# Attention values through the output weights in two steps instead of one, on eight cores

**Profile.** One profiled execution on the slowest core, in us unless ns is written; L12 is line 12 of the kernel. 1 busy time (PEld: TensorE's weight loads), 2 busy tenths in 40 slices (PEclk: granted clock), 3 DMA queues, 4 the chain that ended last, 5 costly groups with the idle time before them and its releaser, 6 DMA issues.

```text
span 106.6 us, 1978 instructions; the slowest of 8 cores (104.5 to 106.6 us)
## 1 busy us (share of the span) xinstructions
PE 95.7 (90%) x618; PEld 66.8 (63%) x618; DVE 76.2 (71%) x256; ACT 57.4 (54%) x165; POOL 39.2 (37%) x53
## 2 busy tenths in 40 slices
PE   6989999989999999899799989989799989988951
PEld 2347355745557648698566564958678768655830
DVE  0322497579997998689999999873557756888462
ACT  0420012148873999474654769996386574353250
POOL 5310000224989531402058988799221100220000
PEclk9997699999999999999999999999999999999996
DMA  1989999995000000000000000000000000000001
GB/s 46 134 257 320 302 265 274 304 321 223 9 0 0 9 0 0 0 0 0 0 0 6 0 0 3 0 3 6 1 0 0 0 0 6 0 0 0 0 0 49
DMA packets 2826, 6.76 MB, mean 63 GB/s; under 512 B 353, under 2 KB 1661, under 8 KB 2561
## 3 DMA queue, kind: packets, MB, share of 16 engines
q1 hardware_dynamic: 2076, 5.78, 18.8%
q10 hardware_dynamic: 741, 0.87, 3.2%
HBM read 6.52 MB, written 0.13 MB: 62 GB/s over the span
## 4 chain that ended last, share of the span: by engine, by line
PE 45%; DVE 30%; POOL 7%; issue 6%; ACT 5%; DMA 3%; DVEq 0%; POOLq 0%
PE bank L1532 7%; PE bank L1716 5%; DVE t_cos L883 4%; DVE t_sin L884 3%; POOL rnorm L659 3%; DMA x<-x_in 3%; PE bank L1565 3%; DVE smax L896 2%; DVE ssq L870 2%; PE bank L1556 2%; POOL kn L669 2%; PE bank L1452 2%; PE bank L1522 2%; POOL rstd L653 2%; PE bank L1542 2%
## 5 line engine op out<-in xcount | busy, mean ns | idle before, releaser
L653 POOL TENSOR_TENSOR rstd<-vareps,minus_half 128x1 f32<-128x1 f32 x10 | 5.5, 552 | 40.0 <-DVE vareps L717 40.0
L659 POOL TENSOR_TENSOR rnorm<-ssqc,minus_half 128x8 f32<-128x8 f32 x8 | 13.1, 1643 | 7.0 <-DVE ssqc L872 7.0
L1166 ACT ACTIVATE prob<-bank,nmax,rnorm 128x128 f32<-128x128 f32 x32 | 14.3, 486 | 0.9 <-DVE nmax L903 0.9
L1452 PE MATMUL bank<-wqk_weights,yT 128*128 128x512 f32 x16 | 8.3, 611 | 1.0 <-ACT yT L1136 1.0
L1532 PE MATMUL bank<-vx,probT 128*128 128x128 f32 x64 | 8.1, 279 | 0.4 <-DVE probT L967 0.4
L675 POOL TENSOR_TENSOR prob<-prob,rinv 128x512 f32<-128x512 f32 x6 | 6.2, 1041 | 6.0 <-DVE rinv L913 5.9
L1307 PE MATMUL bank<-zeros 128*128 128x512 bf16 x14 | 7.3, 521 | 1.0 <-DVE zeros L1103 1.0
L1522 PE MATMUL bank<-head_wvo,yT 128*128 128x512 f32 x16 | 8.1, 599 | 0.0
L1532 PEld LDWEIGHTS bank<-vx,probT 128*128 128x128 f32 x64 | 7.5, 191 | 0.9 <-issue 0.6
L1166 ACT ACTIVATION_READ_ACCUMULATOR prob<-bank,nmax,rnorm 128x1 f32 x32 | 7.4, 232 | 0.0
L1141 ACT ACTIVATE sq<-bank 128x512 f32<-128x512 f32 x8 | 4.8, 599 | 4.6 <-PE bank L1452 4.6
(11 more groups left out here) (275 smaller groups left out, 231.9 us busy)
## 6 DMA issues: line engine op xcount, KB each, us to landing
wqk_weights<-weights_in SPq DMA_DIRECT2D x1, 1536.0 KB, 19.6
wvT_weights<-weights_in SPq DMA_DIRECT2D x1, 1024.0 KB, 11.3
tap_w<-rows_in SPq DMA_DIRECT2D x1, 768.0 KB, 12.3
w_weights<-weights_in SPq DMA_DIRECT2D x1, 682.0 KB, 15.0
wqk_weights<-weights_in SPq DMA_DIRECT2D x1, 512.0 KB, 8.2
q<-weights_in SPq DMA_DIRECT2D x2, 256.0 KB, 11.5
cst<-constants_in ACTq DMA_DIRECT2D x1, 320.0 KB, 6.7
cst<-constants_in ACTq DMA_DIRECT2D x1, 256.5 KB, 5.8
```

Source lines behind the costliest of these rows:

```text
L653: pool.tensor_tensor(rstd[:, a:b], vareps[:, a:b], minus_half[:, 0:b - a], ALU.pow).then_inc(rstd_ready.sem, 1)
L659: pool.tensor_tensor(rnorm[:, b, heads], ssqc[:, b, heads, 0], minus_half[:, :], ALU.pow).then_inc(rnorm_ready.sem, 1)
L1166: last = act.activation(prob[:, b, s, h, :], banks.of("sim", l, b, s)[:, h * 128:h * 128 + 128], ACT.Exp, bias=nmax[:, b, n:n + 1], scale= ...
L1452: pe.matmul(banks.of(*unit)[:, :], yT[:, b, :], wqk[l][:, n * INNER:(n + 1) * INNER], start=True, stop=True).then_inc(*banks.fills(*unit))
```

**Starting point.**

| | before |
|---|---|
| time, median of 3 runs | 108.71 us |
| the profiled execution's own time | 108.41 us |
| its span (slowest core, core 5) | 106.6 us |
| spans of all cores | 104.5 to 106.6 us |
| PE busy | 95.7 us (90%), 618 matmuls |
| PE weight loads | 66.8 us |
| DVE busy | 76.2 us (71%) |
| ACT busy | 57.4 us (54%) |
| POOL busy | 39.2 us (37%) |
| chain that ended last | PE 45%, DVE 30%, POOL 7%, issue 6%, ACT 5%, DMA 3% |

**Reference program.**

```python
def _layer(x, wqkv, qs, ksc, wo, lg, lb, w1, b1, w2, b2):
    h = shift_token(x)                 # features 64: come from the token before
    q, k, v = jnp.split(h @ wqkv, 3, axis=-1)          # 3 x 512
    q, k, v = (to_heads(q), to_heads(k), to_heads(v))  # 8 heads of 64
    q, k = rotary_xpos(l2norm(q) * qs, l2norm(k) * ksc)
    o = local_attention(q, k, v)       # softmax(q k') v in windows of 64
    o = o.transpose(0, 2, 1, 3).reshape(b, n, INNER)
    x = x + o @ wo                     # 512 -> 128
    h = shift_token(x)
    ...                                # layer norm, w1, gate, w2
    return x + h @ w2 + b2
```

**Change tried.** The weights are laid out so that each layer's values are projected as they are (`wv`, 512 columns, heads 0, 2, 4, 6, 1, 3, 5, 7). The probabilities are turned as the exponentials leave them, the first two heads of a half before the last two are there. `av` multiplies them with the values (64 columns a head) into one bank for each half; VectorE divides by the sums as it copies that out (`out_rows`); `oT` turns the result, and `wo` multiplies it with the output weights. `vo`, `nm` and the second projection are gone. The two halves of a token's features stand in the other order in `y1`, so that the second layer's `yT` needs one transpose in place of two matmuls. `ORDER` and `ON_VECTOR` are new throughout, with 20 `warm` steps in place of 14.

```diff
@@ order of the steps (the layers' part)
-    small coef warm.9 agg.0 warm.10 norm.0 vo.0 agg.1 yT.0.0 mask.0.1 magnitudes pk.0.0 norm.1 ss.0.0.1 pq.0.0 add.0.0.1
-    yT.0.1 vo.1 rot.0.0.1 pk.0.1 rot.0.0.0 rot.0.1.1 pv.0.0.0 kn.0.0 pq.0.1 tq.0.0 ss.0.1.1 tk.0.0 kn.0.1 pv.0.1.0
-    mask.0.0 ss.0.0.0 add.0.1.1 rot.0.1.0 scores.0.0 tq.0.1 ss.0.1.0 tk.0.1 sm.0.0.0 sm.0.0.1 pv.0.0.1 scores.0.1
-    sm.0.1.0 nm.0.0.0 sm.0.1.1 vg nm.0.0.1 mask.1.0 pv.0.1.1 pT.0.0.0 pT.0.0.1 nm.0.1.0 nm.0.1.1 wo.0.0 hm.0.0 pT.0.1.0
...
+    warm.9 agg.0 norm.0 warm.10 warm.11 agg.1 tables mask.0.1 norm.1 yT.0.0 warm.12 pk.0.0 ss.0.0.1 yT.0.1 rot.0.0.1
+    pq.0.0 rot.0.0.0 pk.0.1 add.0.0.1 mask.0.0 pv.0.0 kn.0.0 pq.0.1 tq.0.0 tk.0.0 rot.0.1.1 pv.0.1 ss.0.1.1 ss.0.0.0
+    rot.0.1.0 add.0.1.1 kn.0.1 scores.0.0 tq.0.1 sm.0.0.0 ss.0.1.0 sm.0.0.1 warm.13 tk.0.1 vg ri.0.0.0 magnitudes
+    scores.0.1 pT.0.0.0 sm.0.1.0 pT.0.0.1 sm.0.1.1 ri.0.0.1 av.0.0.0 av.0.0.1 ri.0.1.0 pT.0.1.0 rounding oT.0.0.0
+    oT.0.0.1 pT.0.1.1 wo.0.0 ri.0.1.1 av.0.1.0 hs.0.0 hm.0.0 tap.2 tap.1 av.0.1.1 xn.0.0 taps oT.0.1.0 ks oT.0.1.1
...
@@ GpSimd
-            def normalised(l, b, s):
-                pool.wait_ge(*rinv_ready.after(l, b, s))
-                pool.tensor_tensor(prob[:, b, s, :, :], prob[:, b, s, :, :],
-                                   rinv[:, b, HALF * s:HALF * s + HALF].unsqueeze(2).to_broadcast([128, HALF, 128]),
-                                   ALU.mult).then_inc(prob_ready.sem, 1)
@@ VectorE
+            def outputs_normalised(l, b, s):
+                dve.wait_ge(*rinv_ready.after(l, b, s))
+                dve.wait_ge(*banks.full("av", l, b, s))
+                dve.tensor_tensor(per_head(out_rows[:, b, s, :, :].rearrange("p q c -> p (q c)")), per_head(banks.of("av", l, b, s)[:, 0:256]),
+                                  rinv[:, b, HALF * s:HALF * s + HALF].unsqueeze(2).to_broadcast([128, HALF, DH]),
+                                  ALU.mult).then_inc(*banks.frees("av", l, b, s))
-            def normalised(l, b, s):
...
-                for h in range(HALF):
-                    n = HALF * s + h
-                    last = dve.tensor_scalar(prob[:, b, s, h, :], prob[:, b, s, h, :], rinv[:, b, n:n + 1], None, ALU.mult)
-                last.then_inc(vector_prob_ready.sem, 1)
@@ ScalarE, the exponentials
+                    if h == 1:
+                        last.then_inc(first_exp_ready.sem, 1)
                 last.then_inc(*banks.frees("sim", l, b, s))
@@ ScalarE (VectorE has the same as a copy)
+            def outputs_turned(l, b, s):
+                act.wait_ge(*banks.full("oT", l, b, s))
+                act.activation(out_turned[:, b, s, :, :].rearrange("p q i -> p (q i)"), banks.of("oT", l, b, s)[:, 0:256],
+                               ACT.Copy).then_inc(*banks.frees("oT", l, b, s))
@@ TensorE
-                    pe.matmul(u[0:64], y1[:, l - 1, b, 0:DHALF], ident, start=True, stop=False, skip_group_check=True)
-                    pe.matmul(u[64:128], y1[:, l - 1, b, D:D + DHALF], ident, start=True, stop=False, skip_group_check=True)
+                    pe.matmul(u, unshifted(l - 1, b), ident, start=True, stop=False, is_transpose=True, skip_group_check=True)
...
             def weights_turned(l, b, s):
                 pe.wait_ge(*banks.idle("pT", l, b, s))
-                ready = vector_prob_ready if ("nm", l, b, s) in ON_VECTOR else prob_ready
-                pe.wait_ge(*ready.after(l, b, s))
                 for h in range(HALF):
+                    if h % 2 == 0:
+                        pe.wait_ge(*(banks.taken("sim", l, b, s) if h else first_exp_ready.after(l, b, s)))
                     last = pe.transpose(banks.of("pT", l, b, s)[:, h * 128:h * 128 + 128], prob[:, b, s, h, :], ident)
...
-            def values_to_output(l):
...
-                for a in range(HALF):
-                    for g in range(2):
-                        rows = slice(64 * g, 64 * g + 64)
-                        last = pe.matmul(banks.of("vo", l, g)[:, a * 128:a * 128 + 128], wvT[rows, l, a, :], wo[rows, l, a, :],
-                                         start=True, stop=True)
...
-            def values(l, b, g):
...
-                pe.matmul(banks.of("pv", l, b, g)[:, :], yT[:, b, :], head_wvo[:, l, g, :], start=True, stop=True).then_inc(
-                    *banks.fills("pv", l, b, g))
+            def values(l, b):
...
+                pe.matmul(banks.of("pv", l, b)[:, :], yT[:, b, :], wv[:, l, :], start=True, stop=True).then_inc(
+                    *banks.fills("pv", l, b))
+
+            def heads_out(l, b, s):
+                pe.wait_ge(*banks.idle("av", l, b, s))
+                pe.wait_ge(*banks.taken("pv", l, b))
+                pe.wait_ge(*banks.taken("pT", l, b, s))
+                for a in range(HALF):
+                    last = pe.matmul(banks.of("av", l, b, s)[:, a * DH:a * DH + DH], probT[:, b, s, a, :], v[:, b, s, a, :],
+                                     start=True, stop=True)
+                last.then_inc(*banks.fills("av", l, b, s))
+
+            def outputs_turned(l, b, s):
+                pe.wait_ge(*banks.idle("oT", l, b, s))
+                pe.wait_ge(*banks.taken("av", l, b, s))
+                for q in range(2):
+                    last = pe.transpose(banks.of("oT", l, b, s)[:, q * 128:q * 128 + 128], out_rows[:, b, s, q, :], ident)
+                last.then_inc(*banks.fills("oT", l, b, s))
 
             def weighted(l, b):
...
                 for s in range(2):
-                    pe.wait_ge(*banks.taken("pv", l, b, s))
-                    pe.wait_ge(*banks.taken("pT", l, b, s))
-                    for a in range(HALF):
-                        last = pe.matmul(banks.of("wo", l, b)[:, 0:128], probT[:, b, s, a, :], vx[:, b, s, a, :],
-                                         start=(s == 0 and a == 0), stop=(s == 1 and a == HALF - 1))
+                    pe.wait_ge(*banks.taken("oT", l, b, s))
+                    for q in range(2):
+                        last = pe.matmul(banks.of("wo", l, b)[:, 0:128], out_turned[:, b, s, q, :], wo[:, l, 2 * s + q, :],
+                                         start=(s == 0 and q == 0), stop=(s == 1 and q == 1))
```

More of the change, by code:

```diff
@@ L119 @@
 WEIGHT_AT, ROW_AT = places(WEIGHTS), places(ROWS)
+AS_LAID = np.r_[64:128, 0:64]
+EVEN_FIRST = (0, 2, 4, 6, 1, 3, 5, 7)
 def weight_array(i):
@@ L133, in weight_array @@
     put("corr_bv", 0, i["L0_xattn_bv"][:, None])
-    put("lngb", 0, i["L0_ffn_ln_g"].T)
-    put("lngb", LAYERS, i["L0_ffn_ln_b"].T)
+    put("lngb", 0, i["L0_ffn_ln_g"].T[AS_LAID])
+    put("lngb", LAYERS, i["L0_ffn_ln_b"].T[AS_LAID])
     for l in range(LAYERS):
@@ L198 @@
[L198 to L206, removed]
+    warm.0 warm.1 warm.2 sst warm.3 sxn warm.4 warm.5 stx sct sb spk spq warm.6 wvo warm.7 sco vhat small wt warm.8 coef
@@ new lines @@
+    oT.1.1.1 wo.1.1 hm.1.1 hT.1.0 kw xn.1.1 hs.1.1 gu.1.0.0 gu.1.0.1 gu.1.0.2 qw hT.1.1 down.1.0 z_moments.0 gu.1.1.0 vr
+    gu.1.1.1 gu.1.1.2 zn.0 down.1.1 z_moments.1 zT.0 hb.1.1 s1.0 s2.0 hb.0.1 vc.0 zn.1 p1.0 zT.1 p1T.0 p2.0 s1.1 a.0
+    s2.1 p1.1 p2.1 mix.0 vc.1 a.1 hb.0.0 quant.0 p1T.1 tap.0 warm.15 warm.16 mix.1 hb.1.0 quant.1 am.0.0 am.0.1 warm.17
+    hq.0.0 dT.0 h.0.0 h.0.1 dT.1 h.1.0 h.1.1 hq.0.1 am.1.0 hqT.0.0 hqT.0.1 ldr warm.18 warm.19 hqT.1.0 am.1.1 hq.1.0
+    hq.1.1 hqT.1.1 ffn.0 ffn.1
@@ L233, in keys_of, with in_pairs @@
     return [step[1:] for step in told(*wanted)]
+def in_pairs(keys):
+    return [(*key, p) for key in keys for p in range(2)]
 def batches_of(c):
     return range(*CHUNKS[c])
-FILLS = ("sct stx wvo vhat wt coef agg rounding warm yT pT pv wo hs hT gu down vg ks qs kw qw vs zT vc s1 s2 p1T a "
+FILLS = ("sct stx wvo vhat wt coef agg rounding warm yT pT pv av oT wo hs hT gu down vg ks qs kw qw vs zT vc s1 s2 p1T a "
          "dT hqT ffn").split()
@@ L369, in xattn_ffn_stack_kernel @@
         homes = {names: sb(names[0] + "_weights", [128, WEIGHT_AT[names[-1]][1] - WEIGHT_AT[names[0]][0]])
-                 for names in (("corr_w", "corr_bv", "lngb", "b1", "cb"), ("wqk0",), ("wvT", "wo"), ("w1",),
+                 for names in (("corr_w", "corr_bv", "lngb", "b1", "cb"), ("wqk0",), ("wv", "wo"), ("w1",),
                                ("wqk1", "w2", "cw"))}
@@ L385, in xattn_ffn_stack_kernel @@
         wqk = [weight(f"wqk{l}") for l in range(LAYERS)]
-        wvT = weight("wvT").rearrange("p (l a d) -> p l a d", l=LAYERS, a=4)
+        wv = weight("wv").rearrange("p (l o) -> p l o", l=LAYERS)
         wo = weight("wo").rearrange("p (l a d) -> p l a d", l=LAYERS, a=4)
@@ L448, in xattn_ffn_stack_kernel @@
         kn = sb("kn", [128, NB, INNER])
-        vx = sb("vx", [128, NB, 2, HALF, D])
+        v = sb("v", [128, NB, 2, HALF, DH])
+        out_rows = sb("out_rows", [128, NB, 2, 2, 128])
+        out_turned = sb("out_turned", [128, NB, 2, 2, 128])
         qT = sb("qT", [128, NB, 4, 128])
@@ L543, in xattn_ffn_stack_kernel @@
```

(24 more changed lines are left out.)

66 lines of the change are left out of this document (30 added, 36 removed).

**Outcome.** Slower: a run takes 2.7% more time than it did.

| | before | after |
|---|---|---|
| time, median, measured side by side (4 runs each) | 108.58 us | 111.69 us |
| ratio after / before | | 1.027 (1.019 to 1.035) |
| span of core 0 (granted clock 0.998 and 1.000, in the layers 1.00 in both) | 104.5 us | 106.5 us |
| spans of the cores at 1.000, profiled execution | 104.8 to 105.7 us | 106.4 to 106.7 us |
| the attention layers on core 0 | 61.68 us | 63.81 us |

What follows compares the result with a forecast made beforehand. It took TensorE as the bound, with VectorE about equal between 26 and 72 us. On the chain, 7 us gone against 3.5 to 5 us of ladder saved 2 to 3 us: 106.4 us, between 104.0 and 109.2.

Steps and rivals of the forecast that it cites:

- the ladder: Heads' outputs 0.5 to 0.9 us, scaling 0.42, transposes 0.3, copy 0.4: about 1.8 us, four times, taken as 3.5 to 5.
- 7 us counted as gone: On the chain: 1.1 us of weight product, 0.9 of projection, 1.1 of scaling and 4 of accumulation removed.
- TensorE 0.5 to 4 us less: TensorE's work: 10.5 us removed, against added heads' output passes and 2.5 us of transposes; added filling matmuls take some back.
- the 64 passes of the heads' outputs: Added TensorE work: at least half of 8.1 us by columns, 7.5 us if weight loads set the pace.
- The turning's passes: 16 added transposes on TensorE, at 0.15 us each, 2.5 us.
- The halved value projection: On TensorE, the value projection into the output width loses half of its 8.1 us.
- Each of four accumulations of about 2 us shrinks to 1 us: On the chain, the output accumulations get shorter, counted as 4 us gone.
- 1.1 us of weight product at the start: Product of the two weights, counted as gone from the chain, though filled again by matmuls that only keep busy.
- Half of the ladder: Of the 7 us for four unhidden times, half remains if the other batch's work covers two of the four.
- The transposes start after two heads: On the chain, probability transposes begin once two heads are done, without scaling (0.17 + 0.89 us in layer 0) before them.
- roughly even: VectorE gains eight scalings, 3.4 us, against 1.8 us of scaled probabilities and three value copies given up.
- The strongest way to the other side: The ladder's four handoffs a batch all show and full VectorE serves them late: some 1.5 us net cost, 110.2 us.

**Why the prediction was wrong.**

It forecast 106.4 us, between 104.0 and 109.2, and gave a kernel slower by over 2% a chance of 0.11. Measured were 111.69 us against 108.58, a ratio of 1.027 (1.019 to 1.035). The two attention layers, from the first copy of `yT` to the last sum of the feed-forward, went from 61.68 to 63.81 us on a core at full clock, and within 0.1 us of that on the others at full clock; outside them the span of that core was as long as before (42.8 and 42.7 us).

The main cause: what was one accumulation of 2.0 us between the turned probabilities and the residual is now a chain of heads' outputs (2.0 us), scaling, turning, copy and product, and batch 0's residual comes 6.9 us after its last exponential starts, where it was 4.6. The turning with its copy costs most where the product stands early in TensorE's sequence: layers of 67.61 us with it and 63.56 without in one and the same order, 4.05 us over four passages, 1.6 to 1.7 us for the one read. The order of the change puts the product behind the other batch's transposes instead. That hides the turning, so that leaving the turning out alone gave back only 0.2 us, but it gives up the early residual. To the old kernel such an early product was worth 6.0 us (67.71 with it late, 61.68 as it was), part of it through a wait for scaled probabilities that the new kernel doesn't have. With the turning left out, the product early, and the rounding of the weights and GpSimd's tap products elsewhere, the layers came to 62.08 us: 1.7 of the 2.1 us came back.

The step that failed is the price of this chain, the ladder of "about 1.8 us a time", half of it covered. It was added up for the last half of a batch's heads alone. In batch 0 of both layers the two halves went through together: from the first heads' output to the end of the copy it took 4.0 and 3.9 us. In batch 1, from the last half's heads' outputs, it took 2.5 or 2.6 us. The four come to 13.0 us, where 7.2 were priced. Against that stood 7 us counted as gone. Even with the turning left out and the order mended, the layers stayed 0.4 us above before; the prediction's own sum without its transposes and copy (0.7 of each 1.8 us) would have saved 4 to 5 us, an estimate from its terms. So the turning alone isn't what the sum had wrong.

Point by point:

- "TensorE 0.5 to 4 us less" missed, and in its sign. Busy in the layers it went from 57.5 to 59.6 us; over the whole span from 93.8 to 96.6. The mis-sized term is the 64 passes of the heads' outputs, put at 4 to 7.5 us and measured at 7.9. The lower end took them to go by columns. They don't: with 128 columns instead of 64 they took 8.3 us, and their 64 weight loads 7.6 us in both. The turning's passes took 3.0 us for 2.5, the product 4.6 for 4, and the transposes of the probabilities, which the sum left alone, 5.6 for 4.9. The halved value projection (4.2 us) was right.
- That this volume made the kernel slower isn't shown, and most of it is excluded. Of the 2.1 us that TensorE is busier in the layers, 1.2 are matmuls of zeros, and without them the layers took 63.79 us for 63.81. Without the turning they took 63.58, and 63.60 with the 3 us of transposes done on another tensor that nothing waits for. Behind layer 1's last exponentials TensorE is busy for 5.6 of 5.6 us, which suggests volume; but without the turning the same stretch took 5.5 us with TensorE busy 4.5, and 5.0 with the order mended too, for 4.45 before. What the heads' outputs' volume costs there was not isolated.
- "Each of four accumulations of about 2 us shrinks to 1 us" was counted as 4 us gone from the chain. The product did shrink, to 1.1 us, but the heads' outputs stand in series ahead of it. In the ladder they were priced at 0.5 to 0.9 us a batch; measured are 2.0 us in batch 0 and 1.0 for the last half in batch 1, together 2.3 to 3.9 us more over the two layers, an estimate from these durations. Between the forecast saving of 2 to 3 us and the measured loss of 2.0 lie 4 to 5. That this term alone makes the difference was not isolated.
- The "1.1 us of weight product at the start" were counted among the 7 us gone, though the same sentence fills the time again with matmuls of zeros. The layers began 0.3 us earlier (19.81 for 20.09).
- Half of the ladder was to be covered by the other batch's work. But each engine does its steps in its sequence, and what covers one batch's ladder delays the other's: the turning's transposes were done at 39.5 us, but the copy began at 39.87, behind batch 1's exponentials on ScalarE. In the kernel without turning the layer 1 product had its inputs at 70.38 us and began at 72.20, behind transposes waiting for exponentials and eight passes for the other batch. The Trainium skill's page "TensorE: Matmul & The Clock Gate", part 2 ("What happens when you issue a matmul"), says that matmuls stay in program order and only weight loads are pulled ahead; the trace agrees.
- "The transposes start after two heads" gave nothing in layer 0: all eight of batch 0 ran from 35.05 us, with the last exponential from 34.71 to 35.18, as TensorE was busy with batch 1's scores until then.
- VectorE "roughly even" was right (51.8 and 52.4 us in the layers), the scaling of 128x256 too (0.42 us forecast, 0.416 measured). GpSimd's 6 us of scaling are gone, and nothing came back for them.
- The strongest way to the other side, the ladder's handoffs all showing and VectorE serving them late, for 110.2 us, was the nearest; the chance given to it was too small. Its first half came: its net was put at 1.5 us over before and is 2.1 in the layers. Its second half didn't: VectorE stood idle 1.9 us ahead of the eight scalings, 1.8 of them for the heads' outputs. The remaining difference of the medians, 3.1 against 2.1 us, isn't explained; half-clock stretches of single cores lie in both kernels, and it is within the interval.

Left open: the mended order with the turning in it was not run, so 1.7 us is what leaving out the turning and mending the order give together. How much of it the new places of the rounding and of GpSimd's products would give to the kernel with the turning isn't known, and the 4.05 us are from a somewhat different order. Nor is the 0.4 us by which the layers stay above before without any turning given to one cause.

**What to carry to other kernels.**

When a product is split into two smaller ones, sum the stages in series between the producer's last result and the consumer's first for one batch, before counting columns: here 2.0 us of accumulation became 2.0 of heads' outputs, 0.9 of scaling (which had stood ahead of the first transposes), 0.7 of transposes, 0.7 of copy and 1.1 of product, partly overlapped. Price each stage for all that goes through it together: both halves came at once where one was counted. Price a float32 pass of 64 columns like one of 128 where each needs a weight load of its own. And in a sequence tuned so that several waits end together, take away a stage and reorder before calling the stage free: alone it gave 0.2 us here, together with a mended order 1.7.

**What the runs showed of the hardware.**

- Passes of 64 and of 128 columns in float32 with 128 weight columns each took 272 and 277 ns, 7.9 and 8.3 us for 64 of them; their weight loads took 7.6 us for both, 119 ns of busy time a load, though a single one lasted 192 ns by its own row. The Trainium skill's page "TensorE: Matmul & The Clock Gate", section "LDWEIGHTS (loading the stationary operand)", has a load's time go by its columns alone, P / 1.2 ns, which is an estimate of 107 ns for 128; the trace agrees in that 64 and 128 columns of data left it alike, and the busy time a load is within 12 ns of it, the single duration isn't.
- Two VectorE instructions with all inputs in SBUF, begun while GpSimd multiplied two SBUF tensors of 128x512, ended just behind it. A 128x4 one took 0.79 us instead of 0.16 and ended at 67.77 us, where GpSimd's first product of two in 2.50 us ends at 67.74; a 128x128 one took 1.27 instead of 0.33 and ended at 84.96, GpSimd's at 84.88. The Trainium skill's page "SBUF — State Buffer", section "SBUF: two separate sides", tells of a port pair shared by the two, which a GpSimd instruction, or a VectorE one with two SBUF inputs or in a two-port mode, holds for its whole length if it starts first; the trace agrees in both places. With GpSimd's product moved there, to where GpSimd is free, the step `yd` came 0.7 us later behind the layers' end.
- Single cores fall to half clock for a while though TensorE is busy ahead of it and throughout. Core 6 of the kernel after was at 0.50 from 15 to 25 us, busy 4.00 us of the 4 ahead of it and 10.00 of the 10 in it. Core 5 of the kernel before was at 0.57 on average from 9 to 13 us, busy 3.53 of the 4 ahead and 4.00 of the 4 in it. It differs from core to core of one execution, so that cores doing the same work ended between 106.4 and 110.9 us.
